# Two groups of attention operands loaded in one block in the middle of the projection stage, in place of one group in three parts

## The edit

The three part loads of group 0 (q behind the store of batch 1's second half, k and v behind the two stores of batch 2) go. One block of loads takes their place: q, k and v of groups 0 and 1, 26 transfers and 4 MB, issued before the store of batch 1's first half, once all stores of batch 0 have landed. The buffers of group 1 therefore exist from the first stage on (`EARLY = 2`). The second stage loads group 2 at its start and group 3 behind `rows(0, 0)`, as before. The order of the waits of all other engines is unchanged.

```diff
-        EARLY_PARTS = {(1, 1): "q", (2, 0): "k", (2, 1): "v"}
...
-            def load_attention(what):
-
-
-                if what == "v":
-                    for i in range(4):
-                        sp.wait_ge(v_out[i], 16 * TPB // 4)
-                else:
-                    for h in range(2):
-                        sp.wait_ge(parts_out[h], 16 + 16)
-                stacks.load(sp, d, 0, 0, what)
+            def load_attention():
+
+                for i in range(4):
+                    sp.wait_ge(v_out[i], 16 * TPB // 4)
+                for h in range(2):
+                    sp.wait_ge(parts_out[h], 16 + 16)
+                for hg in range(stacks.EARLY):
+                    stacks.load(sp, d, 0, hg)
...
                     if b + 1 < BATCH:
                         load(b + 1, h)
+                    if (b, h) == (1, 0):
+                        load_attention()
+
                     store(b, h, 2 if (b, h) == (BATCH - 1, 1) else 1)
-                    if (b, h) in EARLY_PARTS:
-                        load_attention(EARLY_PARTS[b, h])
...
-    EARLY = 1
+    EARLY = 2
...
-            for hg in range(stacks.EARLY, HG0 - 1):
+            stacks.load(sp, d, 0, stacks.EARLY)
+            rows(0, 0)
+            for hg in range(stacks.EARLY + 1, HG0):
                 stacks.load(sp, d, 0, hg)
-            rows(0, 0)
-            stacks.load(sp, d, 0, HG0 - 1)
             over_groups(group)
```

More of the change, by code:

```diff
@@ L518, in add, with load @@
             self.v_in.append(a.sem(f"v_in{i}"))
-    def load(self, sp, d, b, hg, what="qkv"):
+    def load(self, sp, d, b, hg):
         tok = bass.ds(b * SEQ, SEQ)
-        for name, stack, side, first_blk in (("q", self.q, 0, 0), ("k", self.k, 1, QK_BLK // 2)):
-            if name not in what:
-                continue
+        for stack, side, first_blk in ((self.q, 0, 0), (self.k, 1, QK_BLK // 2)):
             for s, pair in enumerate(PAIRS1):
@@ L530, in load @@
                     sp.dma_start(stack[hg][at:at + D0].bitcast(F32), heads).then_inc(self.qk_in[hg], 16)
-        if "v" in what:
-            src = d["v0"][tok, hg * G0 * VS0:(hg + 1) * G0 * VS0].rearrange("(t p) c -> p t c", p=P)
-            sp.dma_start(self.v[hg][:].rearrange("p t j c -> p t (j c)"), src).then_inc(self.v_in[hg], 16)
+        src = d["v0"][tok, hg * G0 * VS0:(hg + 1) * G0 * VS0].rearrange("(t p) c -> p t c", p=P)
+        sp.dma_start(self.v[hg][:].rearrange("p t j c -> p t (j c)"), src).then_inc(self.v_in[hg], 16)
 def phase_attention0(nc, d, keep, weights, stacks, shared):
```

## The program it belongs to

```python
qkv = jnp.einsum('bsc,oc->bso', x, w_qkv).reshape(B, S, 3, H, D)
q = layer_norm(qkv[:, :, 0], q_gamma, q_beta)
k = layer_norm(qkv[:, :, 1], k_gamma, k_beta)
v = qkv[:, :, 2]
q, k = apply_rope(q, k)
q = q.astype(jnp.float32) * scale
attn = jnp.einsum('bqhd,bkhd->bhqk', q, k)
attn = jax.nn.softmax(attn, axis=-1)
out = jnp.einsum('bhqk,bkhd->bqhd', attn, v).reshape(B, S, C)
```

## The kernel as it stood

| | before |
|---|---|
| median of three runs | 2064.06 us |
| the profiled execution: time, span | 2062.01 us, 2060.3 us |
| TensorE busy | 1816.1 us (88%) |
| VectorE busy | 1464.3 us (71%) |
| ScalarE busy | 1124.0 us (55%) |
| GpSimd busy | 497.2 us (24%) |
| mean granted TensorE clock | 0.924 |
| DMA | 245.84 MB, mean 119 GB/s |

### Profiler output for the unedited kernel

The page is one execution under the profiler, slowest core; times in us unless marked ns, Lnnn a source line. Parts: engine busy times, 40 slices in busy tenths (PEclk is TensorE's granted clock), DMA queues, the critical chain, the costliest instruction groups (busy, mean ns, idle before and its releaser), DMA issues. The chain is left out here.

```text
span 2060.3 us, 33425 instructions
## 1 busy us (share of the span) xinstructions
PE 1816.1 (88%) x12399; PEld 1108.8 (54%) x12399; DVE 1464.3 (71%) x2332; ACT 1124.0 (55%) x2185; POOL 497.2 (24%) x601
## 2 busy tenths in 40 slices
PE   8967999999999999599999879999999628999960
PEld 4532333333333333388888745555656327998860
DVE  7868999999999993376776455566656336666637
ACT  4622888888888889322323215454545414445526
POOL 5740341100000000132222122114242431433323
PEclk9965999999999999799999969999999858999985
DMA  5887345743452302113543364546462306444316
GB/s 178 279 232 140 53 110 182 186 117 54 68 83 59 54 21 68 46 51 103 169 138 113 130 164 106 137 91 162 104 159 66 119 20 195 136 130 154 129 42 225
DMA packets 168605, 245.84 MB, mean 119 GB/s; under 512 B 26846, under 2 KB 102531, under 8 KB 168464
## 3 DMA queue, kind: packets, MB, share of 16 engines
q1 hardware_dynamic: 140512, 178.77, 35.1%
q0 software_dynamic: 11696, 33.62, 4.6%
q10 hardware_dynamic: 16256, 31.59, 4.4%
HBM read 141.10 MB, written 100.66 MB: 117 GB/s over the span
## 5 line engine op out<-in xcount | busy, mean ns | idle before, releaser
L861 DVE TENSOR_REDUCE b_mx<-b_PM 128x2 f32<-128x1024 f32 x512 | 621.1, 1225 | 22.6 <-PE b_PM L717 17.0
L829 ACT ACTIVATE b_probs<-b_PS 128x512 f32<-128x512 f32 x1024 | 551.2, 598 | 84.8 <-PE b_PS L765 65.8
L717 PE MATMUL b_PM<-b_kst,b_qst 48*128 48x512 f32 x768 | 283.4, 465 | 3.3 <-DVE b_mx L861 3.3
L765 PE MATMUL b_PS<-b_qst,b_kst 50*128 50x512 f32 x768 | 280.7, 454 | 0.7 <-ACT b_probs L829 0.7
L2186 ACT ACTIVATE d_probs<-d_PS 128x512 f32<-128x512 f32 (+3 forms) x384 | 166.8, 496 | 189.5 <-PE d_PS L2099 188.9
L2224 DVE TENSOR_REDUCE d_mx<-d_PM 128x2 f32<-128x1024 f32 (+1 forms) x192 | 180.2, 951 | 113.7 <-PE d_PM L2051 63.6
L765 PEld LDWEIGHTS b_PS<-b_qst,b_kst 50*128 50x128 f32 x768 | 116.1, 185 | 162.0 <-ACT b_probs L829 142.4
L742 PE MATMUL b_PO<-b_probs,x_v 128*32 128x256 f32 x2048 | 166.7, 398 | 2.1 <-ACT b_outT L819 0.2
L742 PE MATMUL b_PO<-b_probs,b_vst 128*32 128x256 f32 x2048 | 163.2, 391 | 2.7 <-ACT b_outT L819 0.9
L2149 POOL TENSOR_SCALAR_AFFINE_SELECT d_probs<-d_probs 128x128 f32<-128x128 f32 x256 | 77.5, 315 | 270.6 <-ACT d_probs L2186 266.2
L2427 ACT ACTIVATE f_h<-f_PH,w_b 128x512 f32<-128x512 f32 x96 | 66.2, 689 | 140.3 <-PE f_PH L2386 130.0
(11 more groups left out here) (271 smaller groups left out, 3503.9 us busy)
## 6 DMA issues: line engine op xcount, KB each, us to landing
halves<-a_parts SPq DMA_DIRECT2D x7, 2048.0 KB
qk<-c_halves ACTq DMA_DIRECT2D x7, 2048.0 KB, 12.3
w_w<-L_ffn_fc1T SPq DMA_DIRECT2D x12, 1024.0 KB, 4.8
w_w<-L_ffn_fc2T SPq DMA_DIRECT2D x12, 1024.0 KB, 5.5
b_qst<-halves SPq DMA_DIRECT2D x72, 128.0 KB, 5.0
b_kst<-halves SPq DMA_DIRECT2D x72, 128.0 KB, 7.4
d_qst<-qk SPq DMA_DIRECT2D x36, 256.0 KB, 4.6
d_kst<-qk SPq DMA_DIRECT2D x36, 256.0 KB, 6.8
```

The source lines that it names most:

```text
L717: mm = pe.matmul(PM[t % MTILES][:, r], qst[buf][at, p, qt * P:(qt + 1) * P], kst[buf][at, p, kh * BLK:(kh + 1) * BLK], start=True, stop=True)
L765: pe.matmul(PS[bank(s)][:], kst[hg][at, p, kt * P:(kt + 1) * P], qst[hg][at, p, half * BLK:(half + 1) * BLK], start=True, stop=True).then_ ...
L829: act.activation(probs[:, s % RING], PS[bank(s)][:], ACT.Exp).then_inc(exped, 1)
L861: dve.tensor_reduce(mx[:, :, p, qt, kh], PM[t % MTILES][:], AX.X, ALU.max)\
```

## On the chip

New time over old: 1.0077, so slower.

| | before | changed |
|---|---|---|
| median | 2067.19 us (8 runs, 2060.24 to 2074.8) | 2083.85 us (8 runs, 2074.24 to 2089.18) |
| ratio | | 1.0077, 95% interval 1.0047 to 1.0106 |
| the profiled execution's span | 2060.3 us | 2091.0 us |
| its mean granted clock | 0.924 | 0.915 |

The changed kernel is slower by 0.77%, which is 15.9 us (9.7 to 21.9) of 2067. Bytes and work are the same. The profiled execution of the changed kernel is its longest (2092.72 us), so its 30.7 us over the profile of before is more than the change costs at the median.

A forecast was written before the change was run, and what follows sets the result against it. The prediction took TensorE to bound the first stage, with each store having one 14 us interval to land. It added a 23 us standstill and 7 us of lower clock to 2064, giving 2094 us, range 2074 to 2112.

The forecast's parts named there:

- the store must have landed by about 77 us: First stage: batch 1's first store, ready at 61.60 us, must land by about 77, before ScalarE needs its buffer again.
- the block can start at 56.5: First stage, sync queue: the 26 transfers may start when the store of 47.85 us has landed, at about 56.5.
- the loads run at some 135 GB/s and not at a store's 325: Early block: 4 MB keep the DMA engines busy about 29 us, as groups 1 and 2 did in the kernel before.
- the prediction's own sum at a store's rate: Strongest other side: 4 MB in 13 us, store lands near 77 to 80, stall 0 to 3 us, 2066 us; chance 0.13.
- the block ends near 94 and the store near 100 us, a pause of 23 us: First stage: loads with v stores between them (8 us) end near 94, store 7 us later; ScalarE, then TensorE stand still.
- the lower clock costs 7 us more: After the pause: idle TensorE falls to the lower clock, 14 us at 1.2 GHz; a matmul-bound stage loses about half.
- nothing comes back from the loads that were taken away: Group 0's 2 MB in later intervals and group 1's load after the barrier are not on the path: no gain.

## Looking back

### Why the prediction was right, and why it forecast twice the loss

The changed kernel took 2083.85 us at the median, 0.77% (0.47 to 1.06%, or 15.9 us) more than the kernel before. The prediction was slower, 2094 us within 2074 to 2112. Direction, mechanism and range held; the amount, 30 us, was about twice the measured one.

**The main cause.** The sync queue works in order, and every 14 us the projection stage needs a store landed and an x loaded through it. The change puts 4 MB of attention operands into it in one piece, and they occupy it for 31.4 us (56.5 to 87.9). The store behind them lands at 92.9 us; ScalarE needed its buffer at 77.7 and waits 15.3 us, TensorE as long. With TensorE's clock at 1.2 GHz for about 6 us behind it, the second stage begins 17.8 us late. Three variants show that it is the queue's load: with one group in the block (2 MB) the wait is 1.8 us and the second stage 1.9 us late; with the block directly behind the store the wait goes over to TensorE, for the x load, and is 19.5 us (kernel +1.0%); with both groups spread over three stores, in the places of the kernel before, the delay is 8.3 us (kernel +0.6%).

**That the store must have landed by about 77 us, and that the block can start at 56.5.** Right: ScalarE stood idle from 77.66 us, and the block's first load was issued at 56.50.

**That the loads run at some 135 GB/s and not at a store's 325.** Right, and the deciding step: the prediction's own sum at a store's rate gives a loss of 0 to 3 us. (4 MB in the 29 us that it read are 145 GB/s; the 135 did not enter the sum.) The prediction took the rate from the same loads in the second stage of the kernel before and gave no reason for it. The runs show one: each q or k transfer goes into 16 neighbouring partitions. The same rows were copied, in the block's place, into buffers that nothing reads. Into 16 neighbouring partitions they moved at 147 GB/s with the DMA engines full, and cost ScalarE 11.4 us. Into 16 partitions 7 apart they moved at 203 GB/s in 64.6% of the engines' time, with room for v stores beside them (298 GB/s together), and the wait was 3.4 us. Each was run once. The Trainium skill, page "SBUF — State Buffer", section "Door 1: The DMA port swizzle", states that DMA bandwidth depends on how many of 16 SBUF ports the partitions reach, and gives 4 ports and 104 GB/s for partitions 0 to 15. The 147 GB/s here is of that order; it is more, which may be as successive transfers lie in different 16 partitions (no run here separates that). v, 512-byte pieces into all 128 partitions, is the cheap part: taking its 1 MB out of the block shortened the wait by only 4.0 us.

**That the block ends near 94 and the store near 100 us, a pause of 23 us.** This is the term that was mis-sized. 29 us for the loads and 8 us for the v stores between them were added up; together they took 31.4 us. The v stores mostly fit in beside the loads. The same 4 MB at the start of the second stage of the kernel before, without v stores, and then the block of the changed kernel (56.5 to 87.9 us), in which ScalarE's queue, q10, moved 2.10 MB of v:

```profile
DMA packets 3606, 4.29 MB, mean 151 GB/s; under 512 B 768, under 2 KB 2816, under 8 KB 3605
```

```profile
DMA packets 4750, 7.01 MB, mean 223 GB/s; under 512 B 560, under 2 KB 2608, under 8 KB 4750
...
q10 hardware_dynamic: 1152, 2.10, 24.9%
```

A "DMA share" of 1.0 at some 150 GB/s was here, as the copies show, engines held up by the destination and not engines out of bandwidth. The store itself then landed 5.0 us behind the last load instead of 7: ScalarE stood still and issued no v store between 76.55 and 95.66 us, and from 86 to 96 us the DMA engines moved 397 GB/s. The pause was 15.3 us.

**That the lower clock costs 7 us more.** Too much: 2.5 us. The size came from the second stage, where the clock stayed at 1.2 GHz until about 204 us; behind this pause TensorE, busy without gaps, was back at 2.4 GHz after about 6 us. The cost hardly depended on the length of the pause either: with waits of 5.8, 11.3, 15.3 and 19.5 us in the different kernels the second stage began 2.3 to 2.7 us later than the wait alone explains, and the 1.8 us pause of the kernel with one group in the block cost nothing of this kind. How long the low clock lasts is not a constant to be carried from one stage to another. The profiled execution of the changed kernel lost another 9.8 us early in the second stage (mean clock 0.60 against 0.77 over 70 us from the same place of the stage). From the stage's start to its second attention store it took 110.9 us, the kernel before 101.1, the one with one group in the block 98.2, the spread one 102.0, the one whose block leaves v out 98.3, and the one with the block behind the store 106.7. The two longest follow the two longest pauses, but with one profile of each kernel it stays open whether the pause makes a late return likelier.

**That nothing comes back from the loads that were taken away.** Right. The second stage up to its second attention store took 98.2 us with group 1 still loaded in it, and 102.0 us with group 1 loaded early and spread. The 23 and 7 us of the prediction were measured as 15.3 and 2.5, 17.8 together, and nothing stood against them; the median's 15.9 us agrees within its interval.

### What to carry to other kernels

A queue that works in order has a budget: per interval between two deadlines, add up the time (not the bytes) of all that stands in it, and treat every transfer behind a long one, prefetches too, as late by its length. Take the time of a transfer from a stretch where that same shape ran, since the partitions it goes to can matter more than its bytes. If an early load has no deadline of its own, cut it into pieces that fit into the spare time of each interval, and check that the sum fits.

### What the runs showed of the hardware that was not expected

- 16 partitions 7 apart instead of side by side, with the same 4 KB pieces from the same source: 0.61 MB instead of 0.44 over 3 us, in 64.6% instead of 102.1% of the DMA engines' time, and 8.0 us less wait for the transfer behind them. Issuing such a transfer took 0.64 us instead of 0.46.
- A queue of stores to DRAM beside such loads: 223 GB/s while the block ran, 2.10 MB of it stores of v, and 151 GB/s for the loads without them, the DMA engines full both times.
- After a pause of 15 us of all engines, TensorE returned from 1.2 to 2.4 GHz within about 6 us of dense products of 128 rows. In the second stage, whose products use 48 or 50 rows, or 128 rows and 32 columns, it did so in the same execution only at about 246 us, some 43 us after the stage's score products began at 203 us; in the kernel before some 19 us after they began.
- After a pause of 4.9 us the same four projection products took 3.77 us, as after one of 15 or 19 us; after one of 1.8 us they took 1.98 us.
